# Router weights centred ahead of the y norms, top-2 by halves inside Newton steps, projections with three part buffers

### What does this kernel compute?

```python
x = L0_attn_a_h                                              # (8, 512, 128)
x = x + additive_attention(layernorm(x), Wl, Wr, att_l, att_r, Wf, ln_gamma, ln_beta)
x = x + ffn(layernorm(x), router_w, w1, w2)
x = x + windowed_attention(layernorm(x), Wq, Wk, Wv, Wo, bo)
x = x + ffn(layernorm(x), router_w, w1, w2)

def ffn(x, router_w, w1, w2):        # 8 experts, top 2
    logits = xf @ router_w.T
    topv, topi = top_k(logits, 2);  topw = softmax(topv)
    sort_idx = argsort(topi.reshape(-1))          # entries in the order of their experts
    chunks = xf[src[sort_idx]].reshape(8, n * 2 // 8, d)      # equal chunks
    y = gelu(chunks @ w1) @ w2                                # per chunk
    return zeros.at[rev].add(y * sw)                          # summed per token

def windowed_attention(x, Wq, Wk, Wv, Wo, bo):   # 16 heads of 8, a window of 128 keys
    q, k = rotary(x @ Wq.T), rotary(x @ Wk.T);  v = x @ Wv.T
    return softmax(masked(q @ k.T * 8 ** -0.5)) @ v @ Wo.T + bo
```

### Which lines change?

First router: the product that centres the router weights is issued after the products with `Wf`, and ScalarE copies it out ahead of the y norms. TensorE then does five products of zeros with 512 columns (`spin`), and one of 256 columns behind each group's transposes. The logits go to two PSUM banks, one for each half of the groups, and the top-2 operations (`choose`) are done for each half, inside Newton steps in the first layer; in the second, the second half follows them. Projections: all loops are unrolled; `rot_ready` is opened at the start of VectorE's program; the first group's rotations lie between the Newton steps of the second half; there are three part buffers, one of them new memory; the last group's second part is copied in the first slot of the attention, and the loads of quarters 2 and 3 stand behind all stores.

```diff
+PART_BUFS = 3
-        part = [... for k in (0, 2)]
+        third = sb("third", [P, 2 * PARTS * N], BF16)
+        part = [v[:, 0:2 * PARTS * N].rearrange("p (m c n) -> p m c n", m=2, c=PARTS)
+                for v in (third[:], quarter[2].bitcast(BF16), quarter[0].bitcast(BF16))]
# SyncE
-            store_parts(0, 0)
-            store_parts(0, 1)
-            sp.wait_ge(parts_out[0], 16)
-            for i in range(1, GROUPS // 2):
-                for u in range(2):
-                    if i > 1:
-                        load_qk(0, (i - 2) * 2 + u)
-                    store_parts(i, u)
+            for g in range(GROUPS):
+                store_parts(g)
+                if g == 2:
+                    sp.wait_ge(parts_out[0], 16)
+                    load_qk(0, 0)
+                if g == 4:
+                    load_qk(0, 1)
+            for q in range(2, NQUAD):
+                load_qk(0, q)
# GpSimd
-            pool.wait_ge(parts_out[0], 16 * (GROUPS // 2))
+            pool.wait_ge(parts_out[2], 16 * len(range(2, GROUPS, PART_BUFS)))
# ScalarE
+            act.wait_ge(rw_centred, 1)
+            act.activation(rwc[:], bank[4][:, 0:E], ACT.Copy).then_inc(rw_ready, 1)
             for half in range(2):
                 act.wait_ge(a_dve, 4 + half)
...
-            act.wait_ge(rw_centred, 1)
-            act.activation(rwc[:], bank[4][:, 0:E], ACT.Copy).then_inc(rw_ready, 1)
...
+            def first_part(g):
+                if g >= PART_BUFS:
+                    act.wait_ge(parts_out[g % PART_BUFS], g // PART_BUFS * 16)
+                for m in range(2):
+                    act.wait_ge(qk_ready, g * 2 + m + 1)
+                    act.activation(part[g % PART_BUFS][:, m, 0], qk[:, g % 2, m], ACT.Copy).then_inc(part1, 1)
+            def second_part(g):
+                for m in range(2):
+                    act.wait_ge(rest1, g * 2 + m + 1)
+                    act.activation(part[g % PART_BUFS][:, m, 1], qk[:, g % 2, m], ACT.Copy).then_inc(part2, 1)
+            act.activation(warm[:], zeros[:, 0:1], ACT.Exp)
...
+                if isinstance(g, int) and (g, s) == (0, 0):
+                    second_part(GROUPS - 1)
# VectorE
+            dve.sem_inc(rot_ready, 4)
...
-            make_rstd(LN_1, 0, last_stats)
-            make_negms(0)
...
+                if r == 1:
+                    make_rstd(LN_1, 0, choose_first)
+                    make_negms(0)
+                    make_rstd(LN_1, 1, choose_second)
+                else:
+                    make_rstd(LN_3, 1, choose_first)
+                    for k in range(11):
+                        choose(1, k)
-                make_rstd(LN_1 if r == 1 else LN_3, 1, between)
...
+            def rotate_first(k):
+                if k % 2 == 1 and k < 13:
+                    at = k // 2
+                    if at < 4:
+                        rotate(0, at // 2, at % 2)
+                    else:
+                        join(0, at - 4)
-                make_rstd(LN_2, 1)
+            make_rstd(LN_2, 1, rotate_first)
...
-            dve.sem_inc(rot_ready, 4)
# TensorE
-            pe.wait_ge(centre_made, 1)
-            pe.matmul(bank[4][:, 0:E], centre[:], rwT[:, 0:E], start=True, stop=True).then_inc(rw_centred, 1)
             pe.wait_ge(a_dve, 3)
             for b in range(GROUPS):
...
+            pe.wait_ge(centre_made, 1)
+            pe.matmul(bank[4][:, 0:E], centre[:], rwT[:, 0:E], start=True, stop=True).then_inc(rw_centred, 1)
+            def spin(cols):
+                pe.matmul(bank[7][:, 0:cols], zeros[:, 0:P], zeros[:, 0:cols], start=True, stop=True)
                     pe.wait_ge(rw_ready, 1)
+                    pe.wait_ge(y_summed, GROUPS)
+                    for _ in range(5):
+                        spin(512)
                     for g in range(GROUPS + 1):
                         if g < GROUPS:
                             turn_raw(1, g)
+                            spin(256)
                         if g >= 1:
                             route(1, g - 1)
```

More of the change, by code:

```diff
@@ L203, in hybrid_block @@
         lg = sb("lg", [P, TILES, E])
-        raw_lg = bank[2][:, 0:TILES * E].rearrange("p (t e) -> p t e", e=E)
+        raw_lg = [bank[2 + half][:, 0:TILES // 2 * E].rearrange("p (t e) -> p t e", e=E) for half in range(2)]
         centre = sb("centre", [P, P])
@@ L253, in hybrid_block @@
         qk = quarter[3].rearrange("p (u m n) -> p u m n", m=2, n=N)
-        part = [quarter[k].bitcast(BF16)[:, 0:2 * PARTS * N].rearrange("p (m c n) -> p m c n", m=2, c=PARTS)
-                for k in (0, 2)]
+        third = sb("third", [P, 2 * PARTS * N], BF16)
+        part = [v[:, 0:2 * PARTS * N].rearrange("p (m c n) -> p m c n", m=2, c=PARTS)
+                for v in (third[:], quarter[2].bitcast(BF16), quarter[0].bitcast(BF16))]
         vE = sb("vE", [P, TILES + 1, HB * VW])
@@ L271, in hybrid_block @@
         mark = sb("mark", [P, P], BF16)
+        warm = sb("warm", [P, 1])
         def dram(name, shape, dt=F32):
@@ L352, in hybrid_block @@
         part3 = sem("part3")
-        parts_out = sems("parts_out", 2)
+        parts_out = sems("parts_out", PART_BUFS)
         v_ready = sem("v_ready")
@@ L482, in _, with store_parts @@
             ffn(1)
[L485 to L489, removed]
+            def store_parts(g):
+                sp.wait_ge(part3, 2 * g + 6)
+                dst = qk_dram[g:g + 1].rearrange("t m c d h n -> (d h) (t m c) n")
+                sp.dma_start(dst, part[g % PART_BUFS].rearrange("p m c n -> p (m c) n")).then_inc(parts_out[g % PART_BUFS], 16)
             def load_qk(g, q):
@@ L506, in _ @@
             sp.wait_ge(mark_in, 16)
-            store_parts(0, 0)
-            store_parts(0, 1)
-            sp.wait_ge(parts_out[0], 16)
-            for i in range(1, GROUPS // 2):
-                for u in range(2):
-                    if i > 1:
-                        load_qk(0, (i - 2) * 2 + u)
-                    store_parts(i, u)
-            for u in range(2):
-                sp.wait_ge(parts_out[u], 16 * (GROUPS // 2))
+            for g in range(GROUPS):
[7 more added lines that the diff above has]
+                load_qk(0, q)
+            for k in range(PART_BUFS):
+                sp.wait_ge(parts_out[k], 16 * len(range(k, GROUPS, PART_BUFS)))
             with sp.Fori(1, GROUPS) as g:
@@ L606, in _, with rests @@
             pool.sem_inc(part3, 4)
-            def rests(g, u):
-                if have(g, 1):
-                    for m in range(2):
[L611 to L619, removed]
+            def rests(g):
+                for G, done in ((g - 1, 1), (g, 0)):
+                    if not 0 <= G < GROUPS:
+                        continue
+                    piece = part[G % PART_BUFS]
+                    for m in range(2):
+                        if done:
+                            pool.wait_ge(part2, G * 2 + m + 1)
+                            pool.tensor_tensor(piece[:, m, 2], qk[:, G % 2, m], piece[:, m, 1], ALU.subtract).then_inc(part3, 1)
+                        else:
+                            pool.wait_ge(part1, G * 2 + m + 1)
+                            pool.tensor_tensor(qk[:, G % 2, m], qk[:, G % 2, m], piece[:, m, 0], ALU.subtract).then_inc(rest1, 1)
+            for g in range(GROUPS + 1):
+                rests(g)
             pool.wait_ge(v_copied, GROUPS + 2)
@@ L766, in normalise, with project @@
                 ins.then_inc(xn_ready[2], 1)
[L768 to L771, removed]
+            def first_part(g):
[8 more added lines that the diff above has]
+                    act.activation(part[g % PART_BUFS][:, m, 1], qk[:, g % 2, m], ACT.Copy).then_inc(part2, 1)
+            def project(g):
+                if g < GROUPS:
+                    copy_xn(2, g, g % 2)
+                if g >= 1:
                     hold(v_ready, g + 2)
@@ L775, in project @@
                         vE[:, bass.ds((g - 1) * GT + 1, GT), :].rearrange("p t (h c) -> p (t h) c", c=VW)[:, :, 0:HDB],
[L776 to L788, removed]
-            act.sem_inc(v_copied, 2)
[L791 to L794, removed]
+                        bank[6 + (g - 1) % 2].rearrange("p (th c) -> p th c", c=HDB), ACT.Copy).then_inc(v_copied, 1)
+                if g >= 2:
+                    second_part(g - 2)
+                if g >= 1:
+                    first_part(g - 1)
+            act.sem_inc(v_copied, 2)
+            act.activation(warm[:], zeros[:, 0:1], ACT.Exp)
+            for g in range(GROUPS + 2):
+                if g < GROUPS:
+                    normalise(g, g % 2)
+                if g == GROUPS // 2 - 1:
                     act.wait_ge(a_dve, 9)
-                if not isinstance(g, int) or g >= 1:
-                    project(g - 1, 1 - u)
-            by_group(act, normalise_project, 3, first=4)
+                if g >= 1:
+                    project(g - 1)
             act.wait_ge(qk_ready, 2 * GROUPS)
@@ L1041, in ffn, with choose, bc @@
                 ch = new_chain()
```

(66 more changed lines are left out.)

### Where does the old version spend its time?

One profiled execution on the slowest core, in us unless ns is written; L12 is line 12 of the kernel. 1 busy time (PEld: TensorE's weight loads), 2 busy tenths in 40 slices (PEclk: granted clock), 3 DMA queues, 4 the chain that ended last, 5 costly groups with the idle time before them and its releaser, 6 DMA issues.

```text
span 848.9 us, 17768 instructions
## 1 busy us (share of the span) xinstructions
PE 639.6 (75%) x5348; PEld 451.7 (53%) x5348; DVE 452.5 (53%) x1360; ACT 469.5 (55%) x1131; POOL 496.8 (59%) x524
## 2 busy tenths in 40 slices
PE   2842775978787606958999999999967597888850
PEld 1232643755565403536777777777664375555540
DVE  6559571211111167967999999999757121111114
ACT  1406452755454304849988898989756153333320
POOL 0050007777777501978888897888700677777750
PEclk9955556999998956978999999999985699999985
DMA  5000041222222260363333322232002123222219
GB/s 203 0 1 1 1 150 47 78 78 75 78 78 75 66 223 0 120 211 114 98 94 83 86 86 80 81 86 56 1 1 100 45 62 95 75 78 78 75 45 295
DMA packets 50641, 69.95 MB, mean 82 GB/s; under 512 B 7856, under 2 KB 37808, under 8 KB 50480
## 3 DMA queue, kind: packets, MB, share of 16 engines
q1 hardware_dynamic: 41744, 51.37, 19.1%
q0 software_dynamic: 8192, 16.92, 6.8%
q10 hardware_dynamic: 672, 1.25, 0.5%
HBM read 48.47 MB, written 21.04 MB: 82 GB/s over the span
## 4 chain that ended last, share of the span: by engine, by line
POOL 36%; issue 21%; PE 18%; DMA 9%; DVE 9%; SPq 3%; ACT 2%; POOLq 1%; ACTq 1%; DVEq 0%
POOL sb_results L645 14%; POOL sb_results L581 11%; POOL y_dram L590 9%; PE bank L1408 4%; PE ps_s L1430 3%; DMA sb_w2b<-in_w 2%; PE ps_s L1322 2%; DMA y_dram<-sb_results,sb_yrow_i 2%; DMA sb_results<-y_dram 2%; SPq L500 1%; DMA qk_dram<-sb_results 1%; POOL sb_vd L629 1%; PE ps_s L1315 1%; DVE sb_stat L849 1%; POOL sb_vp L628 1%
## 5 line engine op out<-in xcount | busy, mean ns | idle before, releaser
L581 POOL DMA_INDIRECT sb_results<-xn_dram,sb_token_i x128 | 122.5, 957 | 158.5 <-DVE sb_token_i L1134 120.1
L645 POOL TENSOR_TENSOR sb_results<-sb_results,sb_pack_third 128x512 f32<-128x512 f32 x128 | 162.8, 1280 | 33.2 <-ACT sb_results L815 32.8
L821 ACT ACTIVATE sb_results<-ps_s,sb_nm 128x128 f32<-128x128 f32 x512 | 147.6, 385 | 14.3 <-DVE sb_nm L1242 11.2
L590 POOL DMA_INDIRECT y_dram<-sb_results,sb_yrow_i x128 | 125.1, 977 | 45.4 <-issue 37.5
L751 ACT ACTIVATE sb_results<-ps_s 128x512 f32<-128x512 f32 x96 | 57.3, 597 | 167.5 <-PE ps_s L1430 167.5
L1430 PE MATMUL ps_s<-sb_xs,sb_w1b 128*128 128x512 f32 x192 | 109.1, 713 | 40.9 <-DMA sb_w2b<-in_w 38.6
L1438 PE MATMUL bank<-sb_w2b,sb_results 128*128 128x128 f32 x1024 | 120.1, 275 | 0.0
L1438 PEld LDWEIGHTS bank<-sb_w2b,sb_results 128*128 128x128 f32 x1024 | 117.2, 192 | 1.4 <-issue 1.0
L1238 DVE COPY_PREDICATED ps_s<-sb_causal,ps_s 128x256 f32<-128x256 int32 x256 | 97.1, 423 | 17.8 <-PE ps_s L1480 16.5
L1150 DVE TENSOR_TENSOR sb_both<-sb_results,sb_chosen 128x8 f32<-128x8 f32 x32 | 5.5, 171 | 178.5 <-PE ps_s L1417 178.5
L1242 DVE TENSOR_REDUCE sb_nm<-ps_s 128x2 f32<-128x256 f32 x256 | 95.9, 417 | 0.0
(11 more groups left out here) (169 smaller groups left out, 976.2 us busy)
## 6 DMA issues: line engine op xcount, KB each, us to landing
sb_hw<-qk_dram SPq DMA_DIRECT2D x32, 288.0 KB
sb_kb<-qk_dram SPq DMA_DIRECT2D x288, 32.0 KB
sb_results<-y_dram SPq DMA_DIRECT2D x12, 512.0 KB, 8.4
qk_dram<-sb_results SPq DMA_DIRECT2D x8, 768.0 KB, 5.5
xn_dram<-sb_hw SPq DMA_DIRECT2D x8, 520.0 KB, 4.0
sb_w1b<-in_w SPq DMA_DIRECT2D x16, 256.0 KB, 2.7
sb_w2b<-in_w SPq DMA_DIRECT2D x16, 256.0 KB, 3.4
sb_results<-xn_dram,sb_token_i POOLq DMA_INDIRECT x128, 2.5
```

What stands on the lines that cost most here:

```text
L581: pool.indirect_dma_start(xg[:, k, j, :], None, xn_dram[n], bass.IndirectOffsetOnAxis(ap=token_i[:, s:s + 1], axis=0))\
L590: pool.indirect_dma_start(y_dram[n], bass.IndirectOffsetOnAxis(ap=yrow_i[:, s:s + 1], axis=0), ys[:, k, j, :], None).then_inc(y_out[r][k], 16)
L645: pool.tensor_tensor(pTc[:, s % LANES].rearrange("p (k q) -> p k q", q=P), pT[:, s % LANES].rearrange("p (k q) -> p k q", q=P), C["causal_ ...
L821: ins = act.activation(pb[:, s0 % LANES, k, :], ps_s[s0 % 2][:, 2 * k * P:(2 * k + 1) * P], ACT.Exp, bias=nm[:, s0 % 2, k:k + 1])
```

### What were the times without the change?

| what | value |
|---|---|
| median of 3 runs | 849.73 us (848.01 to 852.43) |
| the profiled execution's own time | 850.68 us |
| its span in the trace | 848.9 us |
| granted TensorE clock, mean of the span | 0.848 |
| busy: TensorE matmuls, weight loads | 639.6 us (75%), 451.7 us (53%) |
| busy: GpSimd, ScalarE, VectorE | 496.8, 469.5, 452.5 us (59%, 55%, 53%) |
| chain that ended last: GpSimd, issue, TensorE, DMA, VectorE | 36%, 21%, 18%, 9%, 9% |

### Faster or slower?

Run time went down by 0.73%.

The changed kernel takes 843.94 us (median of 20 runs, 841.66 to 850.11) where the kernel before takes 850.27 us in the same rounds (20 runs, 846.05 to 857.03): 0.9927 of it, 95% interval 0.9908 to 0.9945, or 6.3 us less. The profiled execution took 845.16 us with a span of 843.4 us and a mean granted clock of 0.857.

The account below looks back on a forecast made before the run. Two stretches could move, the first router and the projections, where GpSimd sets the pace. 849.7 - 11.5 (projections) - 1.4 (second router), first router zero, gave about 837 us, range 828 to 846.

Parts of the forecast that it names:

- The projections, -11.5 us forecast: Projections ahead of the windowed attention: GpSimd starts about 5.5 us earlier, masking begins near 376.5; 11.5 us gained.
- the 6 that the sum leaves for it: Projections: third buffer removes the last two groups' waits for stores; in the 11.5 us with the 5.5 us earlier start.
- On the path, since the attention follows at once: Projections into windowed attention: the whole 11.5 us head start counts as gained in the kernel's time.
- the way back: Strongest way to the other side: router loses 6 us, stores queued among loads give back attention's head start; 852 us.
- The first router, zero forecast: Router ahead of the first expert layer: 6.5 us gained or 6 us lost, depending on TensorE's clock; counted as zero.
- -6.5: First router, if the clock holds: a group takes about 2 us with its added matmul; 6.5 us gained.
- +6: First router, if the clock falls and stays: added 256 columns cost about 0.9 us a group; 6 us lost.
- The second router, -1.4 us forecast: Second router: the 5.45 us top-2 chain has half its columns left after the logits; about 1.4 us gained.

### Why was the prediction half right?

The forecast was 837 us, 12.7 us less than before; measured is 843.94 us, 6.3 us less. The main cause of the outcome: the projections (up to the windowed attention's first masked weights) got 11.2 us shorter, and the attention behind them gave 5.8 us of it back, because the keys of its third quarter were loaded only after the last store. The score matmul of slot 8 (slots are counted from 0), the first that reads them, waited 3.0 us and the clock fell to half for 3.4 us behind the wait. With the loads moved among the stores alone the wait went and the attention took 227.8 us for 234.7, while the projections grew by 2.8 us: a net of 4.1 us in the stretches, found again between two kernels without the added matmuls. In the whole time it is not clear of the noise (840.78 us for 843.94, overlapping intervals).

- **The projections, -11.5 us forecast, -11.2 measured.** The step was that the early rotations start GpSimd 5.5 us sooner, that it then keeps 5.4 us a group, that a third part buffer takes the waits for stores away, and that masking begins near 376.5. It began at 375.7. The pace is right: a pair of subtractions took 2.72 us. The page "GPSIMD Engine Reference" of the Trainium skill, section "Key points", says that GpSimd shares its SBUF interfaces with VectorE and contends with instructions that have two SBUF inputs; the trace agrees: a pair takes 2.72 us beside VectorE's additions and 2.26 us without them. The credits were wrong in part, so the close total is partly luck. Counted from the stage's own Newton step, GpSimd started 4.6 us sooner (16.8 us for 21.4), and taking the third buffer away costs 3.1 us, not the 6 that the sum leaves for it. Most of what remains the forecast did not name: loads that stand behind the stores keep the stores short, and moving them back costs 2.8 us here. So the placement of the loads that helped this stretch is the one that cost the next.
- **"On the path, since the attention follows at once": this step failed.** The forecast counted the whole head start of the projections as gained in the kernel's time. The first slots followed at once, 12.2 us ahead, and ran into the load: from slot 10 on the lead was 6.5 us. The forecast didn't set the issue times of the four loads (349.5, 360.3, 375.4 and 380.5 us) against the slots that read them. It named stores queued among loads as the way back; it was loads queued behind stores.
- **The first router, zero forecast, +1.95 us measured.** The step was to weigh two branches to nothing, -6.5 if TensorE's clock holds through the routing and +6 if it falls and stays. It fell in the 3.7 us of idle time between the added matmuls and the first route and stayed at 0.5. The added columns cost 0.86 us a group (3.31 for 2.45), the logits came 3.8 us later after the y norms' Newton step, and the top-2, done for each half of the groups, gave 1.8 us back, which the forecast credited to the second router only. Without the added matmuls the stretch was 5.1 us shorter and the kernel took 838.37 us; with four more of them in the gap the clock held, the stretch was 10.7 us shorter and the kernel took 834.39 us. So the added matmuls are the second reason that the gain is small, shown by taking them out. The -6.5 does not follow from its own figures, since eight groups at 2 us in place of 2.5 make 4 us; with the clock held a group took 1.72 us.
- **The second router, -1.4 us forecast, +0.6 measured.** The step was that half of the top-2 is left behind the logits. It did shrink by 1.5 us (3.57 for 5.11); the logits came 2.1 us later, and the clock had fallen in the middle of the routing. The halves' gain was right, and was covered by the clock.
- The change of -2.2 us ahead of the y norms was not forecast, and is not shown to be the change's: with the same code there a kernel that only moved the loads showed 60.76 us, like the kernel before with 60.81, and four other edits 57.8 to 58.8 us.

### What carries over to other kernels?

When a stage ends earlier, set the times of every load that the next stage reads against its new slots, not only the first: here a load issued behind the last store of a pipeline came late for the stage that had just been moved forward, and a load issued among the stores delayed them. Work added to keep TensorE's clock up paid here only where it reached through the idle time in front of the stretch that it was for; where it ended 3.7 us too early, it cost its own time at half clock. And an experiment of a few microseconds is best read by stretches between the same events, since untouched stretches moved by up to 4.3 us.

### What did the runs show of the hardware?

Some untouched stretches change with TensorE's clock, with the same code. Windows of the first stage, 51 to 55 us, of the kernel with only the loads moved, then of the changed kernel, whose code is the same up to there:

```profile
51.00:55.00 4.00, 3.22 (x14) 3.06 (x15) 0.90 (x3) 0.07 (x1) 3.01 (x10) 0.50 0.00 0
```

```profile
51.00:55.00 4.00, 2.15 (x18) 2.08 (x18) 2.69 (x9) 0.18 (x1) 2.25 (x10) 1.00 0.00 0
```

The eight products with `Wf` in it took 3.75 us at 0.5 and 2.02 us at 1.0, and the y norms began 2.2 us apart. In the second router the clock fell at different moments of the routing, and the stretch from the Newton step to the counts lay between 17.21 and 21.50 us over six runs of the changed kernel and its edits, which all have the same code there. What decides the moment stays open; no run here took it apart.
